# A graph network and expert layer: node blocks laid from the back, and the schedule of the block products

**Profiler page.** How to read it: one execution, slowest core, us unless ns; L and a number is a source line. 1 busy time by engine, 2 the same in 40 slices (tenths; PEclk the granted TensorE clock), 3 DMA queues, 4 the chain that set the end, 5 groups by cost and what they waited for, 6 DMA issues and landing times.

```text
span 1028.2 us, 23372 instructions
## 1 busy us (share of the span) xinstructions
PE 877.3 (85%) x5196; PEld 770.7 (75%) x5196; DVE 592.4 (58%) x1747; ACT 220.6 (21%) x324; POOL 643.4 (63%) x687
## 2 busy tenths in 40 slices
PE   1488898998998989779988988998999946999992
PEld 1467786877677778668776877887888836999992
DVE  6744554554544545245565564656656634799994
ACT  4001111211111111201111111212111114566661
POOL 3577777777777777277777777777777740031223
PEclk9989998999999999869999988999999977999996
DMA  8434536444446443134435434444443423736530
GB/s 258 128 110 137 176 113 192 120 116 146 121 114 228 120 146 112 50 112 114 147 110 146 122 113 146 119 117 114 118 117 112 151 70 93 207 117 182 179 95 19
DMA packets 75658, 133.84 MB, mean 130 GB/s; under 512 B 19244, under 2 KB 51017, under 8 KB 75512
## 3 DMA queue, kind: packets, MB, share of 16 engines
q0 software_dynamic: 32400, 84.73, 28.6%
q1 hardware_dynamic: 35084, 40.89, 12.9%
q10 hardware_dynamic: 8027, 6.66, 2.1%
HBM read 113.10 MB, written 22.48 MB: 132 GB/s over the span
## 4 chain that ended last, share of the span: by engine, by line
PE 45%; POOL 22%; issue 13%; DMA 10%; DVE 6%; DVEq 2%; ACT 0%; SPq 0%; POOLq 0%; ACTq 0%
POOL ring L514 21%; PE bank L839 14%; PE bank L873 12%; DMA ring<-table,src_rows 8%; PE bank L1014 5%; PE bank L1015 4%; PE bank L1016 4%; DVE accum L1224 3%; PE bank L860 2%; DMA rows<-in_x 1%; DVEq L1356 1%; PE bank L1038 1%; PE bank L1023 1%; PE bank L862 1%; DMA slot_rows<-dispatched 1%
## 5 line engine op out<-in xcount | busy, mean ns | idle before, releaser
L514 POOL DMA_INDIRECT ring<-table,src_rows x608 | 577.9, 951 | 210.4 <-issue 193.7
L839 PEld LDWEIGHTS bank<-hot,ring 128*128 128x128 f32 x2432 | 361.2, 202 | 132.0 <-DMA ring<-table,src_rows 91.7
L839 PE MATMUL bank<-hot,ring 128*128 128x112 f32 x2432 | 395.9, 292 | 66.2 <-DMA ring<-table,src_rows 55.4
L1224 DVE TENSOR_TENSOR accum<-bank,accum 128x224 f32 x626 | 245.1, 392 | 350.2 <-PE bank L839 316.2
L873 PE MATMUL bank<-weights,accum 128*128 128x256 f32 x1280 | 381.3, 397 | 1.3 <-DVE accum L1224 1.3
L873 PEld LDWEIGHTS bank<-weights,accum 128*128 128x128 f32 x1280 | 211.7, 199 | 9.1 <-DVE accum L1224 1.5
L1220 DVE TENSOR_SCALAR hot<-key_iota,key 128x112 f32<-128x112 f32 x626 | 183.7, 296 | 0.0
L563 POOL DMA_INDIRECT out<-y_out,slot_info x32 | 35.9, 1122 | 136.5 <-DVE y_out L1439 129.5
L643 ACT ACTIVATE accum<-empty_rows 128x2048 f32<-128x2048 f32 x37 | 70.8, 1913 | 203.5 <-PE bank L873 186.7
L630 ACT ACTIVATE rows<-bank 128x256 f32<-128x256 f32 x20 | 7.7, 385 | 236.2 <-PE bank L873 236.2
L625 ACT ACTIVATE turned_rows<-bank 128x256 f32<-128x256 f32 x40 | 15.4, 385 | 155.7 <-PE bank L851 147.4
(11 more groups left out here) (175 smaller groups left out, 642.6 us busy)
## 6 DMA issues: line engine op xcount, KB each, us to landing
until_experts<-table SPq DMA_DIRECT2D x1280, 1.0 KB
until_experts<-table ACTq DMA_DIRECT2D x1024, 1.0 KB
w_raw<-in_L_ffn_w SPq DMA_DIRECT2D x16, 1024.0 KB, 6.6
ring<-table,src_rows POOLq DMA_INDIRECT x608
dispatched<-empty_rows SPq DMA_DIRECT2D x16, 393.5 KB
weights<-in_L_gnn_W SPq DMA_DIRECT2D x4, 1024.0 KB, 7.4
slot_rows<-dispatched SPq DMA_DIRECT2D x8, 392.0 KB
slot_res<-dispatched SPq DMA_DIRECT2D x8, 392.0 KB
```

The costliest lines, as they stand in the source:

```text
L514: pool.indirect_dma_start(ring[:, q, :], None, table[l], bass.IndirectOffsetOnAxis(ap=src_rows[:, c:c + 1], axis=0),).then_inc(L[l]["slot" ...
L839: last = nc.tensor.matmul(chunk_sum[c % SUMS][:, h, :], rows_in[:, h * 128:(h + 1) * 128], hot[:, c % HOTS, :], start=True, stop=True)
L1224: return V.tensor_tensor(at, chunk_sum[u % SUMS].rearrange("c h (r n) -> c h r n", r=R), at, ALU.add)
```

**Starting point.**

| what | value |
|---|---|
| measured, median of 3 runs | 1031.75 us (1030.85 to 1032.94) |
| the profiled execution's own time; its span | 1029.95 us; 1028.2 us |
| TensorE busy | 877.3 us (85%) |
| GpSimd busy | 643.4 us (63%) |
| VectorE busy | 592.4 us (58%) |
| ScalarE busy | 220.6 us (21%) |
| gathers (L514) | 608, 951 ns each, 577.9 us |
| chain that ended last | PE 45%, POOL 22%, issue 13%, DMA 10%, DVE 6%, DVEq 2% |

**Reference program.**

```python
def _rgcn_layer(x, W, self_w, b, src, dst, edge_type, num_nodes):
    xW = jnp.einsum('ni,rio->rno', x, W)
    msg = xW[edge_type, src]
    agg = jax.ops.segment_sum(msg, dst, num_segments=num_nodes)
    return agg + x @ self_w + b
...
x = x + _rgcn_layer(relu(_rgcn_layer(_layernorm(x), W1, ...)), W2, ...)
x = x + _L0_ffn_ref(_layernorm(x), ...)
# _L0_ffn_ref: probs = softmax(x @ gate_w + gate_b); expert = argmax; capacity C = ceil(1.25 * T / 8);
# y = (relu(rows @ w1[e] + b1[e]) @ w2[e] + b2[e]) * prob, for rows inside the capacity
```

**Modification.** The 60 places without a node move from the end of the last block to the front of the first, so that every block but the last closes 7 chunks earlier than before and block 18 closes at chunk 299 instead of 306. A block's 16 product steps are taken in 8 chunks instead of 14 (block 18: 8 instead of 6), its sum is added to x right behind them, and it is turned for the gate two chunks later. Block 18 is added, turned and gated within the loop instead of behind it. VectorE loads 32 offsets at a time. GpSimd drains before it waits for an expert's result. ScalarE has one more small square root, on a dummy value, 18 chunks after the third batch begins. The routing masks places in front by a maximum (`away`) where it masked places at the end by a product (`here`).

```diff
--- before.py
+++ after.py
@@ constants @@
-LAST = N - (NK - 1) * P
+BEFORE = NK * P - N
-OFFSETS = 10
+OFFSETS = 32
-STEPS_OF = PER_BLOCK - 2
+AHEAD = BEFORE * PER_BLOCK // P
+STEPS_OF = 8
@@ schedule @@
 def closes(b):
-    return CHUNKS if b == NK - 1 else (NK - 1) * PER_BLOCK + 2 if b == NK - 2 else (b + 1) * PER_BLOCK + LATE
+    return CHUNKS if b == NK - 1 else (b + 1) * PER_BLOCK - AHEAD + (LATE if b < NK - 2 else LATE - 2)
 def opens(b):
-    return (b - HELD) * PER_BLOCK + 2 * PER_BLOCK + EARLY
+    return (b - HELD) * PER_BLOCK + 2 * PER_BLOCK + EARLY - AHEAD
 def w_steps_after(b, u):
-    first, slots = (closes(b) + 2, STEPS_OF) if b < NK - 2 else (closes(b) + 1, CHUNKS - closes(NK - 2) - 1)
-    done = lambda v: min(W_STEPS, max(0, -(-(v - first) * W_STEPS // slots)))
+    first = closes(b) + 2
+    done = lambda v: min(W_STEPS, max(0, -(-(v - first) * W_STEPS // STEPS_OF)))
     return range(done(u), done(u + 1))
 def finish_after(b):
-    return closes(b) + PER_BLOCK
+    return closes(b) + 2 + STEPS_OF
 def added_after(b):
-    return finish_after(b) + 2
+    return finish_after(b)
+def gated_after(b):
+    return added_after(b) + 2
@@ rows of a block @@
         def rows_of(b):
-            return P if b < NK - 1 else LAST
+            return slice(0 if b else BEFORE, P)
         def node_rows(t, k0, k1):
-            return t[k0 * P:k1 * P, :].rearrange("(k p) d -> p k d", p=P)
+            return t[k0 * P - BEFORE:k1 * P - BEFORE, :].rearrange("(k p) d -> p k d", p=P)
         def block_rows(t, b):
-            return t[b * P:b * P + rows_of(b), :]
+            return t[max(b * P - BEFORE, 0):(b + 1) * P - BEFORE, :]
@@ GpSimd, expert part @@
                 e = half * 2 + v
+                if part is None:
+                    pool.drain()
                 pool.wait_ge(y_result, e + 1 + (part or 0))
@@ ScalarE, chunk loop @@
-                    for b in range(NK - 2) if l == 1 else ():
+                    for b in range(NK - 1) if l == 1 else ():
                         if u == finish_after(b) + 3:
                             send_rows(b)
+                    if l == 1 and u == batch_at(LATE_BATCH - 1) + 18:
+                        nc.scalar.activation(other_table[:, :], ones[0:1, 0:1], ACT.Sqrt)
...
-                    for k in range(NK - 2) if l == 1 else ():
-                        if u == added_after(k) + 1:
+                    for k in range(NK - 1) if l == 1 else ():
+                        if u == gated_after(k):
                             take_x(k)
...
-                for b in range(NK - 2, NK):
-                    if l == 0:
-                        relu_rows(S, b)
-                        clear(S, b)
+                if l == 0:
+                    relu_rows(S, NK - 1)
+                    clear(S, NK - 1)
@@ TensorE, late batch @@
                 for k in range(k0, k1):
-                    if nth or k >= NK - 2:
+                    if nth or k == NK - 1:
                         turn_x(k, nth)
@@ VectorE @@
                     if l == 1:
-                        for b in range(NK - 2):
+                        for b in range(NK - 1):
                             if c == added_after(b):
                                 add_block(S, b)
...
                 if l == 1:
-                    for b in range(NK - 2, NK):
-                        add_block(S, b)
+                    add_block(S, NK - 1)
                     route_all(LATE_BATCH)
```

More of the change, by code:

```diff
@@ L55 @@
 LAST_CHUNKS = CHUNKS - (GROUPS - 1) * GROUP_CHUNKS
-WINDOW_PASSES = -(-N // WIN)
+WINDOW_PASSES = -(-NK * P // WIN)
 EXPERTS, FF = 8, 1024
@@ L127, in turned_until @@
 def turned_until(chunk):
-    return (sum(turn_after(b) <= chunk for b in range(NK)), sum(added_after(k) < chunk for k in range(NK - 2)))
+    return (sum(turn_after(b) <= chunk for b in range(NK)), sum(gated_after(k) <= chunk for k in range(NK - 1)))
 def normalised_after(k):
@@ L165, in build @@
         tri = sb("tri", [P, P])
-        here = sb("here", [P, NK])
+        away = sb("away", [P, NK])
         ones = sb("ones", [128, 128])
@@ L351, in _ @@
             for i in range(4):
-                k0, k1 = 5 * i, min(5 * i + 5, NK - 1)
+                k0, k1 = max(5 * i, 1), 5 * i + 5
                 sp.dma_start(x_rows[:, k0:k1, :], node_rows(io["x"], k0, k1)).then_inc(x_in[i], 16)
             sp.wait_ge(rest_zero, 1)
-            sp.dma_start(x_rows[0:LAST, NK - 1, :], block_rows(io["x"], NK - 1)).then_inc(x_in[3], 16)
+            sp.dma_start(x_rows[rows_of(0), 0, :], block_rows(io["x"], 0)).then_inc(x_in[3], 16)
             sp.dma_start(bias_rows[0:B2_AT, :], io["L0_ffn_b1"].rearrange("e (t c) -> (e t) c", c=128))\
@@ L374, in _ @@
             for i in range(5):
-                k0, k1 = 4 * i, min(4 * i + 4, NK - 1)
+                k0, k1 = max(4 * i, 1), 4 * i + 4
                 rows_normalised(sp, 4 * i + 4)
                 sp.dma_start(node_rows(table[0], k0, k1), f_rows[:, k0:k1, :]).then_inc(L[0]["table_in"], 16)
-            sp.dma_start(block_rows(table[0], NK - 1), f_rows[0:LAST, NK - 1, :]).then_inc(L[0]["table_in"], 16)
+            sp.dma_start(block_rows(table[0], 0), f_rows[rows_of(0), 0, :]).then_inc(L[0]["table_in"], 16)
             def load_w1(e):
@@ L474, in _ @@
         def _(pool):
-            pool.memset(rows[64:128, NK - 1, :], 0.0)
+            pool.memset(rows[0:64, 0, :], 0.0)
             pool.drain().then_inc(rest_zero, 1)
@@ L480, in _ @@
             pool.memset(ones[:, :], 1.0)
-            pool.iota(token_i[:, :], pattern=[[P, NK]], base=0, channel_multiplier=1)
+            pool.iota(token_i[:, :], pattern=[[P, NK]], base=-BEFORE, channel_multiplier=1)
             pool.iota(key_iota_i[:, :], pattern=[[1, KEYS]], base=0, channel_multiplier=0)
@@ L496, in _ @@
             pool.tensor_copy(token_f[:, :], token_i[:, :])
-            at = PER_BLOCK - LATE
+            at = PER_BLOCK - LATE + AHEAD
             pool.tensor_copy(bound[:, 0, :], bound_i[:, 0, at:at + CHUNKS])
-            at = PER_BLOCK - EARLY
+            at = PER_BLOCK - EARLY + AHEAD
             pool.tensor_copy(bound[:, 1, :], bound_i[:, 0, at:at + CHUNKS])
-            at = HELD * PER_BLOCK - LATE
+            at = HELD * PER_BLOCK - LATE + AHEAD
             pool.tensor_copy(bound[:, 2, :], bound_i[:, 1, at:at + CHUNKS])
@@ L551, in _ @@
                     pool.indirect_dma_start(
-                        disp, bass.IndirectOffsetOnAxis(ap=slot_to[0:rows_of(k), k:k + 1], axis=0),
-                        rows[0:rows_of(k), k, :], None,
+                        disp, bass.IndirectOffsetOnAxis(ap=slot_to[:, k:k + 1], axis=0),
+                        rows[:, k, :], None,
                         bounds_check=EXPERTS * SLOTS - 1, oob_is_err=False).then_inc(disp_in, 16)
@@ L587, in _ @@
             for j in range(3):
-                nc.scalar.activation(edges_f[0:EDGE_ROWS, j, 1:EDGE_TILES], edges_i[0:EDGE_ROWS, j, 1:EDGE_TILES], ACT.Copy)
-                nc.scalar.activation(edges_f[:, j, 0], edges_i[:, j, 0], ACT.Copy).then_inc(edges_as_f, 1)
+                place = float(BEFORE) if j == 0 else 0.0
+                nc.scalar.activation(edges_f[0:EDGE_ROWS, j, 1:EDGE_TILES], edges_i[0:EDGE_ROWS, j, 1:EDGE_TILES], ACT.Copy,
+                                     bias=place)
+                nc.scalar.activation(edges_f[:, j, 0], edges_i[:, j, 0], ACT.Copy, bias=place).then_inc(edges_as_f, 1)
             act.wait_ge(var_ready, 1)
@@ L632, in relu_rows @@
                     act.wait_ge(S["evicted"], b + 1)
-                    act.dma_start(block_rows(table[1], b), f_rows[0:rows_of(b), b, :]).then_inc(L[1]["table_in"], 16)
+                    act.dma_start(block_rows(table[1], b), f_rows[rows_of(b), b, :]).then_inc(L[1]["table_in"], 16)
             def send_rows(b):
                 act.wait_ge(L[1]["evicted"], b + 1)
-                act.dma_start(block_rows(out, b), x_rows[0:rows_of(b), b, :]).then_inc(over_out, 16)
+                act.dma_start(block_rows(out, b), x_rows[rows_of(b), b, :]).then_inc(over_out, 16)
             def clear(S, b):
@@ L720, in _ @@
                             exponentials(j)
-                for b in range(NK - 2, NK):
-                    if l == 0:
-                        relu_rows(S, b)
-                        clear(S, b)
+                if l == 0:
+                    relu_rows(S, NK - 1)
+                    clear(S, NK - 1)
                 if l == 1:
                     route(LATE_BATCH)
-                    for b in range(NK - 2, NK):
-                        send_rows(b)
+                    send_rows(NK - 1)
                 passes = passes_of(act)
@@ L742, in _ @@
                         act.wait_ge(over_out, NK * 16)
-                    for to, at in ((ring, agg), (f_rows, table[l]), (x_rows, io["x"]))[:2 + l]:
-                        act.dma_start(to[:, 0:NK - 1, :], node_rows(at, 0, NK - 1)).then_inc(F["back_in"], 16)
```

(33 more changed lines are left out.)

**After the run.** New time over old: 1.0100, so slower.

The change took 1044.58 us (median of 20 runs, 1033.21 to 1048.58) against 1031.79 us before (20 runs, 1029.0 to 1036.57): a ratio of 1.0100, with a 95% interval of 1.0075 to 1.0126. I had forecast 1022.5 us. Eight of the 20 executions took 1033.2 to 1040.3 us and twelve 1042.9 to 1048.6 us; the profiled one is among the longer, with 1047.66 us and a span of 1045.9 us, and what sets the two groups apart is not shown. Its span is 17.7 us longer than the profiled one before.

A forecast was written before the change was run, and what follows sets the result against it. The prediction took GpSimd's gathers, one in 1.26 us, to set the pace in both layers. Gains of 6 + 0.8 + 1.3 + 1, about 9 us, gave a forecast of 1022.5 us, range 1016 to 1029.5.

The forecast's parts named there:

- the slack that the ring of 20 gives: Both layers: GpSimd's gathers set the pace, TensorE has slack, so packing products into eight chunks leaves most of each layer's length.
- The gain at layer 2's end: Last chunks of layer 2: routing 15 chunks earlier, no load on chunk 310; last addition about 6 us earlier.
- The late batch: After layer 2's last products: block 18's turn inside the loop, about 0.8 us; dummy square root spares 1.28 us.
- Layer 1's end: Gap between the layers' gathers, 17.36 us: the same relief as at layer 2's end, without routing, about 1 us.
- The drain: GpSimd, ahead of its waits for an expert's result: it waits where GpSimd is idle and should cost nothing.
- My strongest counter-argument: VectorE's 32-offset loads take some 6 us, backlog from chunk 288 outgrows the ring: about 1036 us; chance of slower 0.07.

**Why the prediction was wrong.**

**The main cause.** ScalarE's load of 32 row numbers, about 2.2 us, came to stand right ahead of the copy that the gate's product of blocks 8 to 11 in layer 2 needs, while the packed products left TensorE only a few short chunks before that product. Moving this load by four chunks, and nothing else, took the kernel from 1044.58 to 1023.81 us; the kernel before took 1031.79 us beside the first and 1033.44 us beside the second.

**How the places came to coincide.** ScalarE fetches the rows of chunk 225 one by one from position 153 of its loop on, and every 16 positions it loads 32 row numbers first. A block is 16 chunks, so the load falls on the same phase of every block: 153 is 9 modulo 16. The gate's copy for block b was at phase 7 (position 16b + 39) and came to phase 9 (16b + 25), where the fetch stands first in program order. In one of these blocks, block 9, the load started at 652.40 us and the copy at 655.67 us.

**What it cost.** The copy came 1.65 us later behind the start of the clearing, in which ScalarE empties the block's accumulator (4.37 us against 2.72 with the load moved). TensorE waited 2.12, 1.77, 1.77 and 1.77 us for it in the four blocks. In the second of them, which was followed closely, the granted clock after the wait was 0.50, that is 1.2 GHz, for 9.8 us, which at the full clock is 4.9 us of work. Together that is 6.7 us, and this block took 24.1 us against 17.7 with the load moved (6.4 us more) and 20 us of gathers. The Trainium skill, "TensorE: Matmul & The Clock Gate", section "HAM oscillation — how this bites in real kernels", tells of a matmul kernel that falls back to the low clock at every tile because TensorE waits for data each time; the trace agrees, with 0.50 after the wait here, although the wait is for another engine's copy and not for a DMA, and shorter than the 3 to 5 us of that example. Against the kernel with the load moved, the clearing of block 8 came 5.4 us later (628.37 against 622.95 us) and that of block 12 came 26.3 us later (724.85 against 698.51 us), so 20.9 us arose in these four blocks, as much as the two medians differ by. The 5.4 us lie ahead of the moved load, where both kernels are alike; there the granted clock was 0.77 and 0.89 in the two profiled executions (560 to 605 us), and what made that difference is open. By the end the lag against the kernel before was 24 us in the last addition (847.33 against 823.54 us), of which the shorter end of the program gave 5.5 us back.

**The step that failed: packing the products into eight chunks "only moves TensorE's work inside the slack that the ring of 20 gives".** I compared TensorE's busy time with the gathers' and left out its waits on ScalarE. With the products packed, TensorE had only four chunk sums, of 0.43 us each at the full clock, and the turns to do between a block's last product and its gate, where before there were products of the next block in between. When the products were spread over 14 chunks again and the load kept in the same place, TensorE waited 0.47 us, the clock stayed at 1.00 and the kernel took 1025.09 us. So neither the packing alone (1023.81 us) nor the load's place alone (1025.09 us) loses; the two together do. Once TensorE was behind, the gathers had to wait for ring places: the last one started at 826.14 us, against 808.67 us with the load moved. The lag was not made up behind block 12: the last addition still came 25.4 us later than with the load moved.

**The gain at layer 2's end, forecast as 6 us: mis-sized.** With the load moved the last addition came at 821.96 us instead of 823.54, 1.6 us earlier, and layer 2 had begun 2.1 us earlier. So its own end gave nothing. I had argued that the third batch's routing would lie out of the way once it came 15 chunks earlier. But with it a block still took 27.2 us from copy to copy (776.97 to 804.17 us), against 24.4 us before and 20 us of gathers, and one load of 32 offsets, 2.10 us, now fell into this stretch. TensorE and VectorE had not caught up at the last chunk, 13.3 us behind the start of the last gather against 12.4 before.

**The late batch, forecast as 2.1 us (0.8 for block 18's turn, 1.3 for the wait ahead of the square root): 0.6 us.** From the end of the last products to the start of GpSimd's last instruction that sends rows to the slots it was 14.67 us (854.97 to 869.64) instead of 15.27 (831.16 to 846.43). Both things did leave the path: before, two blocks' turns with their copies and the 1.28 us stood there, and the square root came 2.93 us behind the products (831.16 to 834.09). But VectorE's addition and statistics of the last block follow the products as well, and now they are the path: the square root still comes 2.00 us behind (854.97 to 856.97).

**Layer 1's end, forecast as 1 us: 1.1 us in net, not clear of scatter.** The gap between the layers' gathers went from 17.36 to 14.96 us, and layer 2's first gather came 1.1 us earlier (429.07 against 430.19 us), since layer 1's last one had been 1.3 us later. These are single profiles: the kernel before with the drain alone, whose layers are the same, had a gap of 18.82 us and its last addition at 826.35 instead of 823.54 us, so differences of up to about 3 us between two of them show little.

**The drain, forecast as nothing: 5 to 6.5 us.** It ran where GpSimd is idle, as I had argued, and yet shortened the end of the program from 8.2 to 2.7 us behind the last sending instruction: the drain with which GpSimd ends the program took 6.12 us before and 0.70 to 0.71 us in every kernel that drains earlier. Alone on the kernel before it gave 1026.82 against 1033.31 us; without it the change with the load moved took 1028.94 instead of 1023.81 us, though two of six runs without it were as short. That the kernel with the load moved, at 1023.81 us, lies so near my 1022.5 us is luck and no support for my sum: over half of its gain of 9.6 us came from a term that I had set to nothing.

**My strongest counter-argument, that a load of 32 offsets takes 3.2 times as long as one of ten and so holds VectorE up: wrong in sign.** One took 2.10 us, not 6 us, and going back to ten a load made the change slower still, 1066.58 us. The median of 1.90 us from which I had reckoned stands between two kinds: the loads of ten alternate between 1.06 us or little more and 2.30 us or more. A layer's loads took 56 us with ten and 21 us with 32. Why that came to 22 us here is only partly shown: the load lies twice on the chain over the last chunks, at 2.12 us each, and the next layer's first gather comes 4.7 us later. The Trainium skill, "Runtime: NRT & Kernel Launch", section "Instruction fetch mechanics", gives some 200 ns per register for such loads; by that 32 would take 6.4 us as an estimate. The measurement, here for loads from on-chip memory, decides: 2.10 us for 32 and 1.06 or 2.30 us for ten, so the time does not go by the number of values.

**What to carry to other kernels.**

When work of one engine is packed, look at what it must wait for in the stretch that this empties: a chain of another engine that was hidden behind products comes into the open. Two activities with the same period keep their phase for many rounds, so after any shift of a schedule, work out anew which of them now stands ahead of the other in an in-order engine; here a move by four positions was worth 20.8 us. And a forecast that comes true for the wrong terms is found only by running the terms alone, as the drain was.

**What I had not expected of the hardware.**

- A register load by VectorE's sequencer took 1.06 us or 2.30 us for 10 values, by turns, and 2.10 us for 32; on ScalarE one of 32 took 2.24 us (median). Why they alternate is open.
- A drain of GpSimd ahead of its waits shortened the stretch behind its last sending instruction from 8.1 or 8.2 us to 2.7 us, in all of the eight kernels compared (six with it, two without). The drain with which GpSimd ends the program took 6.12 us in the two and 0.70 to 0.71 us in the six. The reason stays open.
- A wait of 1.77 us, behind shorter ones, was followed by a granted clock of 0.50 over the next 9.8 us; a wait of 0.47 us in the same place was followed by 1.00.
